# A two-layer transformer kernel: row movement of the eight-expert layers, layer norms and logits are rearranged

## What was changed

In the eight-expert layers the list of places is inverted with bf16 products of one-hot rows, so that each tile has a list of the tokens that it holds. POOL then gathers a tile's rows from the stored tokens and scatters its results to a place of its own for each token and choice, tile by tile; SP loads the results back in order, with eight direct transfers. One shared group runs ahead of the loop, three behind it. The choice works on shifted logits rather than on probabilities. In all stages the norms go by pairs of tiles, their transposes are issued at the end of the preceding projection, ScalarE takes copies from VectorE, and the logits are formed in pieces, three of the four groups into one bank. The buffers for sorted rows, and their clearing at the start, are gone. Lines that the listing above already shows are partly left out.

```diff
...
-        self.sorted = nc.dram_tensor("sorted_rows", [L1_TILES * P, D], F32, kind="Internal").ap()
-        self.results = nc.dram_tensor("result_rows", [L1_TILES * P, D], F32, kind="Internal").ap()
         self.tokens = nc.dram_tensor("token_rows", [P + NTOK, D], F32, kind="Internal").ap()
-        self.answers = nc.dram_tensor("answer_rows", [P + NTOK, D], F32, kind="Internal").ap()
+        self.answers = nc.dram_tensor("answer_rows", [RING * P + 2 * NTOK, D], F32, kind="Internal").ap()
...
+        for n in range(pairs):
+            self.before.finish_vector(dve, n)
+            statistics(n)
+            if n:
+                normalize(n - 1)
+        normalize(pairs - 1)
+        dve.wait_ge(self.turned, FT * NG * (k + 1))
+        dve.tensor_copy(c.yt[:, 1, 512 * (NG - 1):], c.bank[5 + 2 * ((NG - 1) % 2)][:, :]).then_inc(self.yt1_last, 1)
...
+            s = slice(2 * n, 2 * n + 2)
+            pool.wait_ge(self.aggr, NT * k + 2 * n + 2)
+            pool.tensor_scalar(c.vareps[:, s], c.mv[:, s, 1], LN_EPS, None, ALU.add).then_inc(self.veps, 1)
+            pool.wait_ge(self.veps, pairs * k + n + 1)
+            pool.tensor_tensor(c.rstd[:, s], c.vareps[:, s], c.mhalf[:, s], ALU.pow).then_inc(self.rstd, 1)
...
+    def turn(self, pe, g):
         c, k = self.c, self.k
...
+        if g == 3 and self.early_logits:
+            self.ready(pe, 1)
+            self.early_logits(pe, 0)
+            self.early_logits(pe, 1)
+        for q in (0, 2):
+            self.normed(pe, 4 * g + q + 1)
+            for f in range(FT):
+                if g >= 2 and q == 0:
+                    if f == 0:
+                        pe.wait_ge(self.yt0, NG * k + g - 1)
+                    else:
+                        pe.wait_ge(self.yt1, (NG - 1) * k + g - 1)
+                for i in (q, q + 1):
+                    mm = pe.transpose(c.bank[4 + 2 * (g % 2) + f][:, P * i:P * i + P],
+                                      c.yn[:, 4 * g + i, P * f:P * f + P], c.identf[:, :])
+                if q == 2:
+                    mm.then_inc(self.turned, 1)
...
     def scalar(self, act):
         c, k = self.c, self.k
         for g in range(NG):
-            act.wait_ge(self.turned, FT * (NG * k + g) + 1)
-            act.activation(c.yt[:, 0, 512 * g:512 * g + 512], c.bank[4 + 2 * (g % 2)][:, :],
-                           ACT.Copy).then_inc(self.yt0, 1)
+            for f, done in enumerate((self.yt0, self.yt1)[0:2 if g < NG - 1 else 1]):
+                act.wait_ge(self.turned, FT * (NG * k + g) + f + 1)
+                act.activation(c.yt[:, f, 512 * g:512 * g + 512], c.bank[4 + 2 * (g % 2) + f][:, :],
+                               ACT.Copy).then_inc(done, 1)
...
+        self.next_norm.turn(pe, 0)
         multiply(NG - 1)
+        for g in range(1, NG):
+            self.next_norm.turn(pe, g)
...
+    def load_results(self, sp):
+        self.region_free(sp)
+        for g in range(NG):
+            for k in range(self.top):
+                sp.dma_start(self.back[k][:, 4 * g:4 * g + 4, :], self.rows_of(self.c.answers, self.spare_rows + NTOK * k, g))\
+                    .then_inc(self.gathered[g].sem, 16)
...
+    def multiply_logits(self, pe, g):
+        c, e = self.c, self.e
+        self.ln.ready(pe, g)
+        if g == 0:
+            self.w_loaded(pe)
+        bank = c.bank[2 if g < NG - 1 else 1]
+        for f in range(FT):
+            for q in range(4):
+                at = 512 * g + P * q
+                mm = pe.matmul(bank[32 * q:32 * q + e, P * g:P * g + P], self.w[:, f, :], c.yt[:, f, at:at + P],
+                               start=(f == 0), stop=(f == FT - 1), skip_group_check=True)
+        if g >= NG - 2:
+            mm.then_inc(self.prod.sem, 1)
...
+        self.multiply_logits(pe, NG - 2)
+        self.multiply_logits(pe, NG - 1)
+        for g in range(NG):
+            if g in (0, NG - 1):
+                pe.wait_ge(self.logits_set.sem, self.logits_set.at(1 if g == 0 else 2))
+            mm = pe.transpose(c.bank[3][:, P * g:P * g + P], self.logits[:, P * g:P * g + P], c.identf[:, :])
         mm.then_inc(self.prod.sem, 1)
...
+    def place_tokens(self, dve, k):
+        then, tiles = self.then, self.tiles
+        then(dve, dve.tensor_tensor(self.eq, self.place, self.hit[k], ALU.mult))
+        then(dve, dve.tensor_reduce(self.placef, self.eq, AX_X, ALU.add))
+        then(dve, dve.tensor_scalar(self.tile_big, self.placef, 1.0 / P, self.BIG, ALU.mult, ALU.add))
+        then(dve, dve.tensor_scalar(self.tile_rows, self.tile_big, -self.BIG, -float(P), ALU.add, ALU.mult))
+        then(dve, dve.tensor_tensor(self.lane[k], self.tile_rows, self.placef, ALU.add))
+        dve.tensor_tensor(self.in_tile[k], over(self.tile_big, 2, tiles), over(self.numbers_big, 1, NT), ALU.is_equal)\
+            .then_inc(self.tile_hot.sem, 1)
+        for g in range(NG):
+            s = slice(4 * g, 4 * g + 4)
+            dve.tensor_tensor(self.lane_hot[k][:, s, :], over(self.lane[k][:, s], 2, P), over(self.lane_row, 1, 4),
+                              ALU.is_equal).then_inc(self.hot.sem, 1)
+            if g == 0:
+                dve.wait_ge(self.tile_hot.sem, self.tile_hot.at(2 * k + 1))
+                dve.tensor_tensor(self.row_parts[k][:, :, 0:tiles], self.in_tile[k], over(self.first_row, 2, tiles),
+                                  ALU.mult).then_inc(self.tile_hot.sem, 1)
...
+    def invert(self, pe, k):
+        n = (2 + k) * self.tiles
+        pe.wait_ge(self.tile_hot.sem, self.tile_hot.at(2 * k + 2))
+        pe.wait_ge(self.scaled.sem, self.scaled.at(k + 1))
+        for t in range(NT):
+            if t % 4 == 0:
+                pe.wait_ge(self.hot.sem, self.hot.at(4 * k + t // 4 + 1))
+            mm = pe.matmul(self.row_bank[:, 0:n], self.lane_hot[k][:, t, :], self.row_parts[k][:, t, 0:n],
+                           start=(k == 0 and t == 0), stop=(k == self.top - 1 and t == NT - 1), skip_group_check=True)
+        mm.then_inc(self.found.sem, 1)
...
+        dve.wait_ge(self.found.sem, self.found.at(1 + self.top))
+        then(dve, dve.tensor_scalar(self.rowf, rows[:, 0:tiles], self.lane_col, None, ALU.max))
+        then(dve, dve.tensor_tensor(self.rowf, rows[:, tiles:2 * tiles], self.rowf, ALU.add))
+        dve.tensor_copy(self.row_in, self.rowf).then_inc(self.rows_set.sem, 1)
...
+    def gather(self, pool, k, y, done):
+        pool.indirect_dma_start(y, None, self.c.tokens[:, :],
+                                bass.IndirectOffsetOnAxis(ap=self.row_in[:, k:k + 1], axis=0)).then_inc(done.sem, 16)
+    def scatter(self, pool, k, o, done):
+        pool.indirect_dma_start(self.c.answers[0:self.spare_rows + self.top * NTOK, :],
+                                bass.IndirectOffsetOnAxis(ap=self.row_out[:, k:k + 1], axis=0), o, None)\
+            .then_inc(done.sem, 16)
...
-        self.all_scattered(sp)
-        def load(j, k):
-            sp.dma_start(self.y[j], c.sorted[bass.ds(k * P, P), :]).then_inc(self.y_in[j].sem, 16)
-        def store(i, j, k):
-            sp.wait_ge(self.o_set.sem, self.o_set.at(k + 1))
-            sp.dma_start(c.results[bass.ds(k * P, P), :], self.o[j]).then_inc(self.o_out[j].sem, 16)
...
+        self.store_tokens(sp)
+        self.load_results(sp)
     def gpsimd(self, pool):
         super().gpsimd(pool)
-        self.scatter(pool)
+        def store(k):
+            pool.wait_ge(self.o_set.sem, self.o_set.at(k + 1))
+            self.scatter(pool, k, self.o[k % RING], self.o_out[k % RING])
+        self.rows_ready(pool)
+        for k in range(RING):
+            self.gather(pool, k, self.y[k], self.y_in[k])
+        pool.wait_ge(self.rows_set.sem, self.rows_set.at(2))
+        for k in range(self.tiles):
+            if k + RING < self.tiles:
+                pool.wait_ge(self.y_turned.sem, self.y_turned.at(k + 1))
+                self.gather(pool, k + RING, self.y[k % RING], self.y_in[k % RING])
+            if k >= 2:
+                store(k - 2)
+        store(self.tiles - 2)
+        store(self.tiles - 1)
         self.region_free(pool)
...
-        self.shared_steps((0, 1), shared_up, shared_down)
+        assert w.shared_tiles == 3
+        pe.wait_ge(self.counters.sem, self.counters.at(2))
+        shared_up(0)
+        self.count_before(pe)
+        shared_up(1)
+        shared_up(2)
+        shared_down(0)
+        self.invert(pe, 0)
+        shared_down(1)
+        self.invert(pe, 1)
+        shared_down(2)
         pe.wait_ge(self.owners.sem, self.owners.at(1))
-        pe.wait_ge(self.s_added.sem, self.s_added.at(2 * 2))
+        pe.wait_ge(self.s_added.sem, self.s_added.at(2))
         for j in range(2):
             turn_y(0, j, j)
         up(0, 0, 0)
         self.every_tile(pe, step)
         down(self.tiles // RING - 1, RING - 1, self.tiles - 1)
         pe.wait_ge(self.o_set.sem, self.o_set.at(self.tiles))
-        self.shared_steps((2, 3), shared_up, shared_down)
+        self.shared_steps((1, 2, 3), shared_up, shared_down)
 
...
```

(129 more changed lines are left out.)

373 lines of the change are left out of this document (179 added, 194 removed).

## The program it belongs to

```python
def _moe_forward(hidden_states, gate_w, w_gate, w_up, w_down, sw_gate, sw_up, sw_down):
    x = hidden_states.reshape(-1, d)
    scores = jax.nn.softmax(x @ gate_w, axis=-1)
    topk_w, topk_idx = jax.lax.top_k(scores, K)          # K = 2 of E = 8
    comb = jnp.zeros((T, E), dtype=x.dtype)
    comb = comb.at[jnp.arange(T)[:, None], topk_idx].add(topk_w)
    g = jax.nn.silu(jnp.einsum('td,edh->teh', x, w_gate)) * jnp.einsum('td,edh->teh', x, w_up)
    routed = jnp.einsum('teh,ehd,te->td', g, w_down, comb)
    shared = jax.nn.silu(x @ sw_gate) * (x @ sw_up) @ sw_down
    return (routed + shared).reshape(b, s, d)
...
x = x + _L1_ffn_ref(_layernorm(x, axis=-1), ...)
```

## The kernel as it stood

| what | value |
|---|---|
| median of 3 runs (lowest, highest) | 2162.53 us (2155.46, 2162.72) |
| the profiled execution, its span | 2164.72 us, 2162.9 us |
| PE busy | 1835.5 us (85%), granted clock 0.895 of full |
| DVE, ACT, POOL busy | 1126.9, 735.5, 501.4 us (52%, 34%, 23%) |
| chain that ended last | PE 70%, DVE 14%, issue 5%, another core or an unknown queue 5% |
| DMA | 123.50 MB, mean 57 GB/s |

### One profiled run, no edit

One profiled execution on the slowest core, in us unless ns is written; L12 is line 12 of the kernel. 1 busy time (PEld: TensorE's weight loads), 2 busy tenths in 40 slices (PEclk: granted clock), 3 DMA queues, 4 the chain that ended last, 5 costly groups with the idle time before them and its releaser, 6 DMA issues.

```text
span 2162.9 us, 32615 instructions
## 1 busy us (share of the span) xinstructions
PE 1835.5 (85%) x10412; PEld 1025.7 (47%) x10413; DVE 1126.9 (52%) x2323; ACT 735.5 (34%) x1423; POOL 501.4 (23%) x852
## 2 busy tenths in 40 slices
PE   7799999999699996769998787699288999976992
PEld 4344444442456663535665364476143444444751
DVE  6688888882522227652221565242547888452423
ACT  3277777775111111111111101022034776611210
POOL 2222222221111113511111303302341222132032
PEclk9599999996699997769999798799688999987996
DMA  3241111123200002010000401233141121012322
GB/s 117 73 135 40 39 39 39 39 98 119 84 17 24 24 20 90 1 46 22 24 22 27 161 1 35 79 102 110 43 102 27 39 39 20 1 39 80 102 90 76
DMA packets 95517, 123.50 MB, mean 57 GB/s; under 512 B 18952, under 2 KB 75816, under 8 KB 94632
## 3 DMA queue, kind: packets, MB, share of 16 engines
q1 hardware_dynamic: 85608, 95.22, 15.1%
q0 software_dynamic: 9792, 26.75, 3.8%
HBM read 78.35 MB, written 42.99 MB: 56 GB/s over the span
## 4 chain that ended last, share of the span: by engine, by line
PE 70%; DVE 14%; issue 5%; another core or an unknown queue 5%; DMA 2%; ACT 1%; POOL 1%; POOLq 0%; DVEq 0%; ACTq 0%
PE psum L1464 12%; PE psum L1027 9%; PE psum L1011 7%; PE psum L1485 6%; PE psum L972 6%; DVE region_a L775 5%; PE psum L1704 5%; PE psum L1676 2%; PE psum L358 2%; PE psum L1907 2%; PE psum L1722 2%; PE psum L1723 2%; PE psum L1474 1%; DVE x_res L1288 1%
## 5 line engine op out<-in xcount | busy, mean ns | idle before, releaser
L775 DVE TENSOR_REDUCE region_a<-psum 128x1 f32<-128x640 f32 (+7 forms) x576 | 527.9, 953 | 109.8 <-PE psum L977 57.6
L879 ACT ACTIVATE region_w<-psum 128x512 f32<-128x512 f32 x864 | 465.5, 600 | 223.7 <-PE psum L1011 220.2
L1464 PE MATMUL psum<-region_w,region_a 128*128 x608 | 273.2, 603 | 1.4 <-DVE region_a L1545 1.2
L1027 PE MATMUL psum<-region_w,region_a 128*32 128x512 f32 (+3 forms) x2304 | 253.8, 514 | 0.8 <-POOL region_w L702 0.6
L702 POOL TENSOR_SCALAR_AFFINE_SELECT region_w<-region_w 128x512 f32<-128x512 f32 x192 | 121.8, 635 | 460.3 <-ACT region_w L879 456.0
L972 PE MATMUL psum<-region_a,y_norm 48*128 48x512 bf16 (+7 forms) x816 | 223.5, 350 | 5.4 <-DVE region_a L775 4.5
L1011 PE MATMUL psum<-y_norm,region_a 51*128 51x512 bf16 (+1 forms) x612 | 206.2, 401 | 8.3 <-DMA y_norm<-region_a 6.4
L1464 PEld LDWEIGHTS psum<-region_w,region_a 128*128 128x128 f32 x608 | 114.7, 194 | 133.3 <-issue 133.3
L1552 DVE TENSOR_TENSOR region_a<-psum,region_a 128x512 f32<-128x512 f32 x76 | 52.6, 692 | 217.1 <-PE psum L1464 217.1
L1676 PE MATMUL psum<-y_t,region_w 128*128 128x512 f32 (+1 forms) x192 | 102.1, 687 | 74.6 <-DVE ctx L1795 54.3
L1485 PE MATMUL psum<-region_w,region_a 128*128 x608 | 137.7, 379 | 1.9 <-ACT region_a L1527 1.9
(11 more groups left out here) (211 smaller groups left out, 2729.3 us busy)
## 6 DMA issues: line engine op xcount, KB each, us to landing
region_a<-sorted_rows SPq DMA_DIRECT2D x78, 128.0 KB
result_rows<-region_a SPq DMA_DIRECT2D x78, 128.0 KB, 1.7
y_norm<-a_q SPq DMA_DIRECT2D x132, 64.0 KB
sorted_rows<-ctx SPq DMA_DIRECT2D x1, 4992.0 KB, 16.4
y_norm<-b_q SPq DMA_DIRECT2D x36, 128.0 KB
region_w<-in_f_wg SPq DMA_DIRECT2D x1, 4096.0 KB, 13.4
region_w<-in_f_wu SPq DMA_DIRECT2D x1, 4096.0 KB, 13.6
region_w<-in_f_wd SPq DMA_DIRECT2D x1, 4096.0 KB, 14.7
```

The costliest lines, as they stand in the source:

```text
L775: dve.tensor_reduce(dst, src, AX_X, ALU.max, negate=True).then_inc(self.ring_done.sem, 1)
L879: act.activation(self.p[col % P_RING][:, :, i % 4, :], c.bank[ST_BANKS[s % 3]].rearrange("p (h t) -> p h t", h=GQ), ACT.Exp, scale=self.sc ...
L1027: mm = pe.matmul(c.bank[ACC_BANK][32 * h:32 * h + 32, P * lo:512], self.vp[slot][:, j, :], self.p[col % P_RING][:, h, lo:4, :], start=(j = ...
L1464: mm = pe.matmul(bank[:, :], self.yt[:, f, :], w[:, f, bass.ds(own * self.hidden + 512 * half, 512)], start=(f == 0), stop=(f == FT - 1))
```

## On the chip

The kernel now needs 3.9% less time.

The changed kernel takes 2074.98 us (median of 4 runs, 2071.96 to 2079.07) against 2158.99 us of the kernel before beside it: ratio 0.9613, 95% interval 0.9583 to 0.9644, so 84 us or 3.9% faster. The profiled execution took 2071.96 us with a span of 2069.9 us.

The account below looks back on a forecast made before the run. The prediction took row movement at the tile loop's ends to bound the kernel in the eight-expert layers. Its terms, −68 + 8 − 24 − 10 − 18 = −112, gave 2050 us, range 2016 to 2090.

Parts of the forecast that it names:

- The way into the loop: Ahead of each eight-expert loop: inverted list (about 12 us) and one gather (about 5 us) replace the scatters, −34 us.
- Norms and logits: All eight norms and the logits product: early logits, tile pairs, ScalarE's copies and earlier transposes give −18 us altogether.
- The loop: Eight-expert loops: POOL's gather and scatter, 2.54 us, fit just under 2.7 us a tile; waits add 4 us per layer.
- Behind the loop: Behind eight-expert loops: direct loads replace 32 gathers; stalls shrink, moved shared work returns 2 × 15 us; −24 us, both layers.
- the stalls: Behind the loops: shared groups stand still 24.69 and 34.86 us while POOL gathers, 60 us together, and would shrink.
- The roots: Next norm's roots behind the loop, waiting on POOL until 1558.85: freed from POOL's queue they give −10 us.
- The total: Whole kernel: terms sum to −112, so 2050 us, range 2016 to 2090; faster 0.94, same 0.02, slower 0.04.
- The strongest way to be slower: Eight-expert loops: POOL takes 4.3 us per tile instead of 2.7, kernel about 2175 us; slower in any way 0.04.
- The argument against it: Against POOL pacing the loop: the issue interval, 2 × 1.27 = 2.54 us for gather and scatter, is just under 2.7 us.

## Looking back

### Why the prediction was right on the whole, and wrong on the loop and what lies behind it

The main cause of the 84 us is that POOL no longer issues 32 indirect transfers ahead of each eight-expert loop and 32 behind it. Ahead of the loop, 32 indirect scatters stood between the places of the rows and the first tile, 52.3 us in each layer. With the inverted list it is one gather, 3.7 and 4.1 us, and the list costs 8.1 and 9.9 us more: 40.5 and 38.3 us less, 79 us in all. 30 us of these are work that was only moved. With a second shared group put back ahead of the loop the way in was 13.9 and 16.5 us longer and the stretch behind the loop 17.7 us shorter each time, and the kernel took 2065.7 us, no longer than the changed one (2075.0 us). So the moved group is not the cause. In that run, which has two shared groups on either side as the kernel before has, the way into the loops is 48 us shorter than before and the stretch behind them 40 us shorter, for both layers together, and the loops are 31 us longer. Beside these, the stretches with the norms and logits are 29 us shorter in the changed kernel.

**The way into the loop, forecast −34 us a layer: right, and a little small** (−40.5 and −38.3 us). The list was forecast at 12 us and costs 8.1 and 9.9 us more than what stood in its place; the first gather was forecast at 5 us and takes 3.7 and 4.1 us until its tile is turned. One reading was incomplete: the loop before did not wait for the scatters alone. SP issued the first tile's load at 1375.37, and PE began the tile at 1385.12, right behind the last step of the shared group ahead of it:

```profile
1378.54 0.59 ACT L1755 ACTIVATE ctx<-psum 96x512 f32<-96x512 f32 x1 [24.65 <-remote]
...
1383.73 1.29 DVE L1800 TENSOR_TENSOR x_res<-psum,x_res 128x512 f32<-128x512 f32 x2 [3.88 <-PE psum L1689]
```

ScalarE took that group's product, done at 1368.7, only at 1378.54, after a wait that no recorded instruction explains ("remote"), 4.7 us after POOL's last scatter. A part of the 52.3 us was thus the same lateness that is told of the loop below.

**Norms and logits, forecast −18 us together: right for the norms, and too small for the whole.** With the norms and projections alone put back, and the logits after the norm, the kernel took 2093.0 us against 2075.0 us, so they give 18 us. The four stretches from a projection to the choice of experts are shorter by 6.3 to 7.9 us each, 28.6 us together. What gains beside the norms is most likely that the logits are formed in pieces, which no run put back alone.

**The loop, forecast +4 us a layer: this step failed.** It became 16.9 and 16.2 us longer (105.8 to 122.7 us, 105.2 to 121.4 us). The step compared POOL's issue of two transfers, 2.54 us, with PE's 2.7 us a tile, and found them to fit side by side. They don't. Where POOL issues indirect transfers with hardly a pause in these traces, the hand-offs between the other engines come late, also those that need nothing of POOL. In a round of three tiles in the changed kernel (timeline: start, duration, engine and line, in brackets the idle time and what ended it):

```profile
1346.42 0.99 POOL L1416 DMA_INDIRECT answer_rows<-region_a  x1 [0.30 <-issue]
...
1347.71 0.97 POOL L1412 DMA_INDIRECT region_a<-token_rows,region_a  x1 [0.30 <-issue]
...
1348.32 0.59 PE L1776 MATMUL psum<-region_w,region_a 128*128 x2
...
1348.75 0.38 PE L1750 MATMUL psum<-identf,region_a 128*128 128x128 f32 x2
...
1349.87 0.42 DVE L1872 COPY region_a<-psum 128x256 f32<-128x256 f32 x1 [0.98 <-PE psum L1750]
1349.90 0.39 ACT L1828 ACTIVATE region_a<-psum 128x256 f32<-128x256 f32 x1 [1.72 <-PE psum L1776]
...
1350.57 0.99 POOL L1416 DMA_INDIRECT answer_rows<-region_a  x1 [1.88 <-ACT region_a L1828]
```

PE's result (L1776) ends at 1348.91 and its turned tile (L1750) at 1349.13; ScalarE and VectorE take them at 1349.90 and 1349.87, though elsewhere in the round they do within 0.12 us. POOL waits for that ScalarE copy in turn (the wait of 1.88 us at 1350.57), so the round takes 9.3 us and not 7.7, POOL's own time for six transfers. Two plain explanations were tried and fell: with the scatters a tile later in POOL's order the loop stayed at 122.7 us, and with a result buffer for every tile, so that no copy waits for a scatter, at 121.4 us. With the gathers replaced by SP's direct loads it fell to 106.1 and 105.0 us and the kernel took 2044.0 us; with the scatters taken out of the loop the tiles came every 2.6 us, but while POOL then issued scatters without a pause PE got 25 products issued in 39 us, against 368 in 80 us before. More data isn't the cause either: with the direct loads the queues moved 100 GB/s in 80 us of the first loop, and with the gathers 84 GB/s. So the density of POOL's transfers is what costs, 33 us in the two loops. What inside the chip delays the hand-offs the runs don't show. The Trainium skill tells of a pair of ports that VectorE and GpSimd lock against each other, with ScalarE waiting for nobody (SBUF — State Buffer, Who interferes with whom). By that rule alone VectorE could be late and ScalarE not; here ScalarE's copy began 0.99 us after its product, so the lock by itself doesn't account for it.

**Behind the loop, forecast −24 us for both layers: this step failed too, though the stalls went as forecast.** The stretch is +3.4 and −7.5 us, −4 us together. The waits of 24.69 and 34.86 us in the chain before were read as time in which the shared groups stand still, 60 us; but they are VectorE's, and PE went on working for a part of them. PE's own idle time there is in the timeline of the kernel before:

```profile
1530.32 5.69 PE L1676 MATMUL psum<-y_t,region_w 128*96 128x512 f32 x8 [15.95 <-DVE ctx L1795]
...
2132.95 6.45 PE L1676 MATMUL psum<-y_t,region_w 128*96 128x512 f32 x8 [26.12 <-DVE ctx L1795]
```

15.95 and 26.12 us, 42 us rather than 60. And the group that moved behind the loop costs 17.7 us there and not 15, by the run that put it back. That run, with two groups behind the loop as before, shows what the stalls were worth: the stretches are 14.3 and 25.2 us shorter than before, 39.5 us, and 39.5 − 2 × 17.7 is the 4 us measured.

**The roots, forecast −10 us: too large.** The additions and the norm behind the first loop are 3.4 us shorter and the additions at the end 0.9 us. VectorE is the limit there, with 3.1 us for each pair of tiles in the changed kernel. In the kernel before it waited for a root only once behind the first loop, for 2.26 us at 1561.24, so most of the delay in POOL's queue was hidden under VectorE's own work: the term was too large.

**The total, forecast 2050 us, in a range of 2016 to 2090: right, by errors that partly cancel.** The two steps that failed gave 25 and 20 us less than forecast, the roots 6 us less; the way in gave 11 us more, the norms and logits 11 us more, and the choice in the four-expert layers, for which the sum had no term, 4 us. Without what those three gave more it would have been near 2100 us, an estimate from these numbers and outside the range, so that it lies inside is in part luck. The strongest way to be slower, POOL pacing the loop at 4.3 us a tile, was the right place to look at, and came true by about a quarter: 3.1 us. The argument against it, that two issue intervals fit under PE's time for a tile, is the step that failed for the loop.

### What to carry to other kernels

An indirect transfer is paid for on POOL one by one, 1.27 us each here, so a stage that waits for all of them (a sort ahead of a loop) is worth turning into one transfer for each step of the loop, even if the list of rows costs several microseconds to make. In a loop keep POOL's queue from running without a pause: one indirect transfer in 2.6 us cost nothing here, two made the loop 15 to 16% longer, and where one of the two can go through another engine's direct queue, it should. And before the wait of a chain is counted as a gain, look at the idle time of the engine that sets the pace in that stretch.

### What the runs showed of the hardware that was not expected

With all scatters of a loop put behind its gathers, POOL issued one every 1.27 us for 39 us, and meanwhile ScalarE and VectorE stood idle for up to 13 us with the product that they needed done, with PE at 25 products in 39 us against 368 in 80 us before, though none of them depended on those transfers. The hand-offs were quick again 5 us after POOL's last scatter in that stretch. The same waits stand in the kernel before: behind the loops, where POOL gathered, VectorE waited 24.69 and 34.86 us, and started 14.0 and 24.2 us after its product was done; ahead of the loops, where POOL scattered, ScalarE waited 24.65 and 25.37 us. In the loop of the kernel before, with two direct transfers a tile from SP and none from POOL, there are none.
